# Moving where ScalarE and VectorE empty a side group within a step of an attention and FFN layer kernel

## What was changed

The constant that says behind which score of a step ScalarE and VectorE read a side group goes from 2 to 1. TensorE's program is the same; its literal `h == 1` in the list of ring uses is now written with the constant, and in ScalarE's program the literal `h == 2` is too. No instruction is added or taken away.

```diff
-    SBANKS, RING, SIDE_AFTER = 3, 4, 2
+    SBANKS, RING, SIDE_AFTER = 3, 4, 1
...
         for h in range(G):
             ring_use += [("turn", *use) for use in turns_after(s, h)]
-            if h == 1 and side[s]:
+            if h == SIDE_AFTER and side[s]:
                 ring_use += [("side", *side[s])]
...
                 for h in range(G):
                     exps(s, h)
-                    if h == 2 and side[s]:
+                    if h == SIDE_AFTER and side[s]:
                         side_op(side[s])
```

## The program it belongs to

```python
x = L0_attn_x
x = x + _L0_attn_ref(_layernorm(x, axis=-1), L0_attn_Wq, L0_attn_bq, ...)
x = x + _L0_ffn_ref(_layernorm(x, axis=-1), L0_ffn_w1, L0_ffn_w2, L0_ffn_w3)

# attention
scores = jnp.einsum('bhqd,bhkd->bhqk', q, k) / jnp.sqrt(jnp.float32(HD))
scores = scores + bias
scores = jnp.where(causal, scores, jnp.finfo(scores.dtype).min)
attn = jax.nn.softmax(scores, axis=-1)
ctx = jnp.einsum('bhqk,bhkd->bhqd', attn, v)
return ctx @ Wo + bo

# FFN
x1 = _bitlinear(x, w1)
x2 = _bitlinear(x, w2)
hidden = jax.nn.sigmoid(x1) * x2
return _bitlinear(hidden, w3)
```

## The kernel as it stood

| | |
|---|---|
| median of 3 runs | 677.22 us (677.1 to 678.31) |
| the profiled execution's own time | 679.13 us |
| its span in the trace | 677.3 us |
| PE (TensorE matmul) busy | 617.9 us, 91% |
| DVE (VectorE) busy | 463.4 us, 68% |
| ACT (ScalarE) busy | 366.2 us, 54% |
| mean granted TensorE clock | 0.976 of full |
| chain that ended last | PE 78%, DVE 9%, ACT 4%, issue 4%, DMA 3% |
| busy between 200 and 300 us | PE 93.76, DVE 69.08, ACT 49.97 us |
| busy between 500 and 600 us | PE 98.16, DVE 72.82, ACT 66.12 us |

### One profiled run, no edit

The page is one execution under the profiler, slowest core; times in us unless marked ns, Lnnn a source line. Parts: engine busy times, 40 slices in busy tenths (PEclk is TensorE's granted clock), DMA queues, the critical chain, the costliest instruction groups (busy, mean ns, idle before and its releaser), DMA issues.

```text
span 677.3 us, 10966 instructions
## 1 busy us (share of the span) xinstructions
PE 617.9 (91%) x3710; PEld 378.2 (56%) x3710; DVE 463.4 (68%) x1189; ACT 366.2 (54%) x770; POOL 118.3 (17%) x146
## 2 busy tenths in 40 slices
PE   1787888889999989999999999899999999999997
PEld 1444555546565646455556575555555555565486
DVE  4357878666776967568787778778788787511075
ACT  2424454564554435647655535467677675576521
POOL 5464300031021220320001212003100000132100
PEclk9959998899999979999999999899999999999999
DMA  8664664555131313543231131136332120011000
GB/s 249 168 176 117 163 145 111 132 171 144 33 80 34 95 32 81 174 128 81 64 69 45 33 88 41 48 80 131 95 97 49 39 76 0 2 42 42 1 17 31
DMA packets 26635, 57.64 MB, mean 85 GB/s; under 512 B 4756, under 2 KB 14484, under 8 KB 22996
## 3 DMA queue, kind: packets, MB, share of 16 engines
q1 hardware_dynamic: 26580, 56.95, 32.8%
HBM read 41.87 MB, written 14.80 MB: 84 GB/s over the span
## 4 chain that ended last, share of the span: by engine, by line
PE 78%; DVE 9%; ACT 4%; issue 4%; DMA 3%; SPq 1%; POOL 0%; ACTq 0%; POOLq 0%
PE pS L940 20%; PE pO L953 19%; PE pM L920 18%; PE pM L895 5%; PE pM L841 3%; PE pM L904 3%; DVE pm L1092 2%; PE pS L943 2%; DVE pM L1095 2%; PE pM L881 2%; PE pS L904 1%; PE pM L847 1%; ACT probs L785 1%; DMA qst<-mT 1%; PE pS L841 1%
## 5 line engine op out<-in xcount | busy, mean ns | idle before, releaser
L785 ACT ACTIVATE probs<-pS 128x512 f32<-128x512 f32 (+3 forms) x640 | 308.5, 545 | 247.0 <-PE pS L943 122.0
L1092 DVE TENSOR_REDUCE pm<-pM 128x1 f32<-128x512 f32 x384 | 240.4, 681 | 64.2 <-PE pM L920 63.2
L920 PE MATMUL pM<-kst,qst 126*128 126x512 f32 (+3 forms) x640 | 240.3, 404 | 22.0 <-ACT qk_hl L742 6.0
L940 PE MATMUL pS<-qst,kst 128*128 128x512 f32 (+3 forms) x640 | 249.7, 406 | 6.6 <-DMA qst<-mT 4.4
L940 PEld LDWEIGHTS pS<-qst,kst 128*128 128x128 f32 x640 | 121.5, 192 | 88.7 <-issue 57.4
L1095 DVE CUSTOM_DVE_ANT_0 pM<-pM,mask 128x128 f32<-128x128 f32 (+3 forms) x256 | 119.3, 517 | 66.0 <-PE pM L920 65.6
L920 PEld LDWEIGHTS pM<-kst,qst 126*128 126x128 f32 x640 | 122.8, 198 | 51.5 <-ACT qk_hl L742 7.0
L953 PE MATMUL pO<-probs,vals 128*17 128x512 f32 (+3 forms) x1280 | 134.9, 540 | 0.0
L953 PEld LDWEIGHTS pO<-probs,vals 128*17 128x17 f32 x1280 | 29.6, 97 | 65.7 <-issue 40.9
L943 PE MATMUL pS<-maskb,identb 128*128 128x128 bf16 x256 | 59.0, 233 | 0.0
L642 POOL TENSOR_TENSOR rstd<-ve,mhalf 128x4 f32<-128x4 f32 (+1 forms) x9 | 8.5, 945 | 219.5 <-DVE ve L1008 219.4
(11 more groups left out here) (145 smaller groups left out, 418.8 us busy)
## 6 DMA issues: line engine op xcount, KB each, us to landing
kst<-parts SPq DMA_DIRECT2D x40, 512.0 KB
parts<-qk_hl SPq DMA_DIRECT2D x32, 256.0 KB, 3.1
qst<-parts SPq DMA_DIRECT2D x32, 256.0 KB, 4.5
ctx_dram<-ctx_raw SPq DMA_DIRECT2D x15, 256.0 KB, 4.0
xin<-in_L_attn_x SPq DMA_DIRECT2D x5, 512.0 KB, 5.4
out<-work SPq DMA_DIRECT2D x8, 256.0 KB, 2.2
work<-ctx_dram SPq DMA_DIRECT2D x7, 256.0 KB
work<-rden_dram SPq DMA_DIRECT2D x7, 256.0 KB
```

The source lines that it names most:

```text
L785: nc.scalar.activation(probs[:, n % PSLOTS, q0:CH], pS[:, n % SBANKS, q0:CH], ACT.Exp)\
L920: pe.matmul(max_bank(x)[:, 0:N], qst[0:R_MAX, u % QSLOTS, h, t * P:(t + 1) * P], kst[0:R_MAX, n % KSLOTS, h, 0:N], start=True, stop=True). ...
L940: ins = pe.matmul(pS[:, n % SBANKS, q0:CH], kst[0:R_END, sl, h, b:b + P], qst[0:R_END, u % QSLOTS, h, q0:CH], start=True, stop=not is_diag ...
L1092: nc.vector.tensor_reduce(dst, bank, AX.X, ALU.max).then_inc(max_free, 1)
```

## Measured

Faster: a run takes 1.1% less time than it did.

The kernel after takes 671.47 us (median of 9 runs, 666.79 to 675.42) against 678.31 us for the kernel before (9 runs, 675.9 to 683.75): a ratio of 0.9892, with a 95% interval of 0.9866 to 0.9918. That is 1.08%, 7.3 us of 677.2, where the prediction had 2.5.

What follows compares the result with a forecast made beforehand. TensorE was taken to bound the kernel; a third of about 9 us of its bank waits, about 3 us, off 677.2 gave 674.2, shaded to 674.7 us, between 671.3 and 677.9.

Steps and rivals of the forecast that it cites:

- TensorE bounds the kernel, and only its waits can be won: Where the change acts, TensorE is busy 94 to 98 of every 100 us, so only its own waits can be won.
- About 9 us are in reach: TensorE's waits for side groups' ring banks, 11.9 us together, less about half of the 6.0 behind k and q evacuations.
- A third of it is won: Of the 9 us of bank waits about 3 us are won; VectorE's backlog makes the next ring use wait.
- the up group that the prediction read: One FFN group: TensorE ended at 231.92, tanh at 232.68, product at 234.03; TensorE idle 0.76 us; bank free near 233.3 instead.
- The other side: Third exponential behind side evacuation: 0.1 us in each of some 70 steps, over what is won, about 681 us; slower 0.13.
- the clock alone: Rival from the experiments, not the prediction: fewer stretches at half clock, not shorter waits, make the gain; no chance given.

## Afterwards

### Why the prediction had the direction and missed the size

The main cause of the gain is that PSUM banks of the attention's v groups and of the output projection and FFN groups are read earlier, so that TensorE no longer waits for them: moving only those kinds gave 672.98 us, a ratio of 0.9896 (0.9853 to 0.994), against 0.9892 for the whole change. By the medians about two thirds come from v, output projection and FFN down groups (0.9936 alone, 0.991 to 0.9962) and a third from FFN up groups (0.9964 alone, 0.9942 to 0.9987); the intervals overlap, so the split is rough. In steps 20 to 44 and 60 to 144, which leave out the stretches that differ by half clock at other places, these two traces were 3.2 and 2.4 us shorter than the one before, the trace with all those kinds moved 6.8, and the whole change 7.0. The k, q, xT and weight groups add something that the medians do not separate.

*TensorE bounds the kernel, and only its waits can be won.* Right: its busy time stayed (617.9 and 618.9 us) and its waits for these banks went. One thing is missing from it: a wait also cost clock afterwards. Behind the 1.65 us wait for the FFN's output TensorE's granted clock averaged 0.58 over the next 4 us, and without that wait it was 1.00. Steps 92 to 100 took 1.0 us less. By the Trainium skill's page "TensorE: Matmul & The Clock Gate", section "What's actually happening", the clock knows only full and half rate; the trace agrees, as windows of 2 us show 1.00 ahead of the fall (434 to 436 us) and 0.50 within it (438 to 440), of which a mean of 0.58 is a mixture.

*About 9 us are in reach, since half of the 6.0 us behind k and q evacuations lie in the head.* Wrong in its parts. All seven of those waits lie behind the first score, three of them in the first three steps, and 1.4 us behind the x2T split belong to the same kind. In reach were 6.0 + 4.0 + 1.9 + 1.4 = 13.3 us. This did not make the error, though: a third of 13.3 would have been 4.4 us, where 7.3 were measured. What the k, q, xT and weight groups gave is small: moved alone, the time was not told from before (0.9986, 0.9954 to 1.0019), and at a like clock it was about 2.4 us less, by an estimate from the runs' times and clocks that takes the clock as scatter (three runs at 0.973 to 0.975 took 677.8 to 679.11 us, six of the kernel before 680.47 to 682.6).

*A third of it is won, because VectorE's backlog makes the next ring use wait instead.* This is the step that failed: in the stretches that can be compared, TensorE's waits fell by 7.0 us, and the time by 7.0 too, of which 1.0 is the clock behind one wait. The share was read from one FFN up group, where VectorE had been busy without a break. For that group it is right, and even high: its 0.76 us wait went, but the kernel after, 0.76 us ahead of the kernel before at the score behind this group, was 0.90 us ahead at the score behind the next up group, so only 0.14 us was won; VectorE's turns behind the product still ran without a break for 3.67 us. In that stretch, steps 28 to 44, a third is about right: 2.5 us of such waits went, 0.7 us of waits for VectorE's maxima came, and the time fell by 0.7 (67.54 to 66.85 us). In steps 80 to 92 it is wrong: TensorE's waits there fell from 3.9 us to none, and the stretch from 57.18 to 54.09 us, so about four fifths were won. The largest wait there was no backlog at all. VectorE had stood idle for 2.93 us while TensorE computed a 3.7 us down group, then took three turns computed after it, and only then read the down group's bank. Nothing was deferred when that order was turned round: in the step with that group alone (91) the kernel after gained 1.8 us. The share of busy time, 69 to 80% for VectorE, did not show this; the idle time in front of the turn did.

The same step overlooked that the bank of an up group has two readers in a row. VectorE's product needs ScalarE's tanh. Moving VectorE alone made the kernel no faster (1.0025, 0.9998 to 1.0051), as it then waited 48.5 us for the tanh instead of 25.8; moving ScalarE alone gave 0.9947 and left most of the FFN waits. In the up group that the prediction read, the tanh ended 1.14 us behind TensorE's end, later than the product ends now (0.87 us; 2.11 before). The estimate counted one turn that was passed, where there were two and an exponential.

*The other side: the third exponential stands behind the evacuation.* It exists and is small as a rule: TensorE's waits for exponentials rose from 1.7 to 2.7 us. The one long new wait, 3.23 us in the profiled execution, was of another kind: TensorE waited for the bank of a k projection, whose read waited 6.40 us for GpSimd, itself held for 8.23 us by a load (3.71 in the kernel before). This execution took 675.42 us, the slowest of nine.

*Was it the clock alone?* No. Three runs of the changed kernel with a mean granted clock of 0.977 took 671.47, 672.0 and 673.46 us, and the six with that clock among 29 runs of the kernel before, in a later comparison, 678.1 to 681.91 us. The clock adds to the scatter and to the cost of some waits. Left open are why the runs with k, q, xT and weights moved alone had a lower clock (0.9743 against 0.9763), by chance or by the change, and how much of the 0.5% with ScalarE alone is the earlier tanh.

The Trainium skill's page "Perfetto Trace Analysis", section "Optimization Strategy", says that a gap that keeps coming back on the engine that should be saturated can mean too few SBUF or PSUM buffers. Here such gaps went with the same four banks, by the order in which they were read; so the trace shows another reason for the same sign.

### What to carry to other kernels

Where engines share a ring of banks, let each reader take them in the order in which they were written; a reader that takes a younger bank first makes the writer wait for both. Move every engine in the chain of readers together, since moving the last alone only makes it stand idle. Before taking a share off an expected gain for a backlog, look at the idle time in front of the work that was passed, wait by wait: where the reader had been idle, behind the down group, all of the 1.65 us wait was won; where it had not, in one up group, 0.14 of 0.76 us.

### What was not expected of the hardware

Right behind a wait of TensorE of 1.65 us its clock stood at half for most of 4 us, though it was busy for 3.97 of them, and this cost another 1.0 us (23.66 against 22.64 us in steps 92 to 100; all eight traces fall to one side or the other by whether the wait was there). So this wait's price was more than half again its length.
